# Half-turn products made one unit earlier, and their loads and stack copies issued ahead of the layer-0 row copies

## The chip, the cores and the metric

The kernel runs on one core of one Trainium2 chip. The metric is the device time of one execution in microseconds. The core has TensorE (PE), VectorE (DVE), ScalarE (ACT), GpSimd (POOL) and SyncE (SP); in this kernel SP issues nearly all direct transfers, one after the other, and GpSimd issues the gathers.

## What is computed

1024 samples each pick one row of 64 numbers out of each of 32 tables. Two layers of pairwise products follow, whose sums over the 64 numbers go through a small three-layer network. Cut to what matters here:

```python
def _cin_layer(h, x0, W, b):
    z = einsum('bhd,bmd->bhmd', h, x0).reshape(bsz, H * M, d)
    return relu(einsum('bcd,oc->bod', z, W) + b[None, :, None])
out0 = _cin_layer(e, e, W0, b0)            # e: (1024, 32, 64), out0: (1024, 128, 64)
direct1 = _cin_layer(out0[:, :64, :], e, W1, b1)
z = concatenate([out0[:, 64:, :], direct1], axis=1).sum(-1)
h = maximum(concatenate([z, dense_ctx], 1) @ W_top1 + b_top1, 0)
h = maximum(h @ W_top2 + b_top2, 0)
y = h @ W_top3
```

In layer 0 a pair of fields (m, n) and the pair (n, m) have the same product, so the kernel forms each once and adds the two weights.

## The kernel before

The samples are cut into 64 blocks of 16; a block has 16 x 64 = 1024 columns. The program is a software pipeline over 64 steps: in step c the engines work on layer 1 of block c and on layer 0 of block c + 1. A step has five units in this order (`FULL_STEP`): layer 1 unit 0, the layer-0 unit, and layer 1 units 1, 2 and 3. For each unit VectorE forms 128 x 4096 products (L442 for layer 1, L454 in two halves for layer 0), ScalarE rounds a part of them to a high part (L686), VectorE subtracts to get the low part (L464), and TensorE multiplies the products by the weights: first the columns left whole, then the split ones, one unit later (both L536).

**Operands.** The gathered rows are stored into a DRAM tensor `xs` (L257, L258), and read back: as `rot`, four tiles in which each field meets the next ones in a ring (L274), as `base`, each field repeated four times (L285), and as the halves `turn_a` and `turn_b` (L266, L268). Layer 1 needs the rows of out0 (after its relu, `act0`, L701) spread over the partitions in the same pattern: this is `spread_hidden`, six transfers from SBUF to SBUF into `hid` (L310), here called the row copies. `hid` has two buffers, used in turn.

**Half turn.** The products of fields 16 apart don't fit the four rotated tiles. They go a way of their own: VectorE forms `turn` (L421, `make_turn`), ScalarE its high part (L693, `high_turn`), VectorE the low part `turn_lo` (L427, `low_turn`); four transfers put the parts one below the other in `stack` (L323, `copy_stack`), and TensorE opens the layer-0 sum with two matmuls on it (L598, `turn_pairs`). They stand right ahead of the layer-0 unit's whole columns in TensorE's order. The half turn for block c + 2 is prepared in step c and used in step c + 1.

**Order.** Each engine has its list of instructions written out by hand, and works through it in order; semaphores tie the lists together. On VectorE and ScalarE the number `TURN_AT` says behind which unit of a step `make_turn` and `high_turn` stand; `low_turn` stands behind the unit after that. SP's list for step c holds, in this order: the rotated loads of block c + 2, the store of block c + 3, the base load of c + 2, the row copies of c + 1, the half-turn loads of c + 3, and the stack copies of c + 2. The waits that matter below: the rotated loads wait until the step before has formed its last product (L291); the base load waits for the step's layer-0 product (L281); the half-turn loads wait until the store of block c + 3 has landed (L264); the row copies wait for the relu of block c + 1 (L302), which itself waits until TensorE is through with that block's layer 0; the stack copies wait for `turn_lo` (L319) and until TensorE has used the stack of the block before (L320).

Of the kernel before, what the change touches and what calls it, by code (L numbers as in the profile page):

```python
# [20 lines left out]
NB = B // BS  # L21
# [23 lines left out]
FULL_STEP = [(1, 0), (0, 0), (1, 1), (1, 2), (1, 3)]  # L45
LAST_STEP = [(1, 0), (1, 1), (1, 2), (1, 3)]
L0_POS = FULL_STEP.index((0, 0))
TURN_AT = 2
TOP1_AT, TOP2_AT = 2, 3


# [12 lines left out]
def unit_index(k, pos):  # L64

    return k * US + (UNITS0 + pos)


def at(c, j):

    return c if j is None else j * BODY + c
# [12 lines left out]
def build_tower(nc, table, ids, field_row, half_scale, w0_direct, w0_mirror, w0h_direct, w0h_mirror, w1,  # L84
# [8 lines left out]
    with ctx:  # L93
# [132 lines left out]
        def steps(eng, step):  # L226

            for c in range(HEAD_STEPS):
                step(c, None)
            with eng.Fori(0, (NB - HEAD_STEPS - TAIL_STEPS) // BODY) as j:  # L230
                for c in range(HEAD_STEPS, HEAD_STEPS + BODY):
                    step(c, j)
            for c in range(NB - TAIL_STEPS, NB):
                step(c, None)

        def wait(eng, s, value):

            if not isinstance(value, int) or value > 0:
                eng.wait_ge(s, value)

        def work_out(eng, *values):

            for value in values:
                if not isinstance(value, int):
                    eng.compute_val(value)

        @block.sync
        def _(sp):
            sp.dma_start(ids_sb[:, :], ids).then_inc(ids_in, 16)
            sp.dma_start(row_of_field[:, :], field_row).then_inc(ids_in, 16)  # L250
            def store(c, j):

                k, g, nth = at(c, j), c % 2, nth_of(c, j, 2)
                sp.wait_ge(gather_done[g], nth * 64)
                lower = xs[k, 0:F, :].rearrange("m (b c) -> (m b) c", c=4 * D)
                upper = xs[k, F:F + HALFTURN, :].rearrange("m (b c) -> (m b) c", c=4 * D)
                sp.dma_start(lower, gathered[g][:, :]).then_inc(store_done[g], 16)  # L257
                sp.dma_start(upper, gathered[g][0:HALFTURN * 4, :]).then_inc(store_done[g], 16)  # L258

            def load_turn(c, j):  # L260

                k, b, nth = at(c, j), c % 2, nth_of(c, j, 2)
                work_out(sp, nth * 32, k - 1)
                sp.wait_ge(store_done[b], nth * 32)  # L264
                wait(sp, turn_made, k - 1)
                sp.dma_start(turn_a[b][:, :],  # L266
                             xs[k, 0:HALFTURN, :].rearrange("m (c n) -> (m c) n", n=CN)).then_inc(turn_loaded[b], 16)
                sp.dma_start(turn_b[b][:, :],  # L268
                             xs[k, HALFTURN:F, :].rearrange("m (c n) -> (m c) n", n=CN)).then_inc(turn_loaded[b], 16)
# [6 lines left out]
            def load_base(c, j):  # L276

                k, b, nth = at(c, j), c % 2, nth_of(c, j, 2)
                done = 1 if j is None and c == 1 else unit_index(k - 2, L0_POS) + 1
                work_out(sp, done, nth * 32)  # L280
                wait(sp, prod_ready, done)  # L281
                sp.wait_ge(store_done[b], nth * 32)
                first = xs[k, 0:F, :]
                src = bass.AP(tensor=first.tensor, offset=first.offset, ap=[[N, F], [0, R], [1, N]])
                sp.dma_start(base[:, 0, :], src).then_inc(base_loaded, 16)  # L285

            def load_rots(c, j):

                k, r, b, nth = at(c, j), c % ROTS, c % 2, nth_of(c, j, 2)
                work_out(sp, unit_index(k - ROTS + 1, 0), nth * 32)  # L290
                wait(sp, prod_ready, unit_index(k - ROTS + 1, 0))  # L291
                sp.wait_ge(store_done[b], nth * 32)
                load_rot(k, r, 0, head_loaded)
                load_rot(k, r, 1, head_loaded)
                load_rot(k, r, 2, tail_loaded)
                load_rot(k, r, 3, tail_loaded)

            def spread_hidden(c, j):

                k, b = at(c, j), c % 2  # L300
                work_out(sp, k + 1, unit_index(k - 1, 0))
                sp.wait_ge(act0_ready, k + 1)  # L302
                wait(sp, prod_ready, unit_index(k - 1, 0))
                for h in range(NHT):
                    s, q = h // 2, h % 2
                    for dst, src, rows_ in (((0, 0, F),) if q == 0 else
                                            ((0, HALFTURN, HALFTURN), (HALFTURN, 0, HALFTURN))):
                        rows_sb = act0[b][F * s + src:F * s + src + rows_, :]
                        part = rows_sb.ap[0][0]
                        sp.dma_start(  # L310
                            hid[b][R * dst:R * (dst + rows_), h, :],
                            bass.AP(tensor=rows_sb.tensor, offset=rows_sb.offset, ap=[[part, rows_], [0, R], [1, N]]),
                        ).then_inc(hid_loaded[b][h], 16)

            def copy_stack(c, j):

                k, b = at(c, j), c % 2
                work_out(sp, k + 1, k)
                sp.wait_ge(turn_lo_ready, k + 1)  # L319
                wait(sp, stack_used, k)  # L320
                for g in range(4):
                    rows_of_part = stack[g * HALFTURN:(g + 1) * HALFTURN, :].bitcast(fp32)
                    sp.dma_start(rows_of_part.rearrange("m (c n) -> m c n", n=CN),  # L323
                                 (turn_hi, turn_lo)[g % 2][b][:, :].bitcast(fp32)).then_inc(stack_loaded, 16)
# [25 lines left out]
            def step(c, j):  # L350
                if c + 2 < NB:
                    load_rots(c + 2, j)
                if c + 3 < NB:
                    store(c + 3, j)
                if c + 2 < NB:
                    load_base(c + 2, j)
                if c + 1 < NB:
                    spread_hidden(c + 1, j)
                if c + 3 < NB:
                    load_turn(c + 3, j)  # L360
                if c + 2 < NB:
                    copy_stack(c + 2, j)

            steps(sp, step)

            sp.wait_ge(zeroed, 2)
# [46 lines left out]
        def _(dve):  # L413
            nc.vector.memset(pooled0[:, :], 0.0).then_inc(zeroed, 1)

            def make_turn(c, j):

                k, b, nth = at(c, j), c % 2, nth_of(c, j, 2)
                dve.wait_ge(turn_loaded[b], nth * 32)
                wait(dve, turn_lo_ready, k)  # L420
                nc.vector.tensor_tensor(turn[:, :], turn_a[b][:, :], turn_b[b][:, :], ALU.mult).then_inc(turn_made, 1)  # L421

            def low_turn(c, j):
                k, b = at(c, j), c % 2
                wait(dve, stack_loaded, (k - 1) * 64)
                dve.wait_ge(turn_hi_ready, k + 1)
                nc.vector.tensor_tensor(turn_lo[b][:, :], turn[:, :], turn_hi[b][:, :].bitcast(fp32),  # L427
                                        ALU.subtract).then_inc(turn_lo_ready, 1)
# [68 lines left out]
            def step(c, j):  # L497
# [8 lines left out]
                for pos, x in enumerate(order):  # L506
# [9 lines left out]
                    before = x, slot, sslot  # L516
                    if pos == TURN_AT and c + 2 < NB:
                        make_turn(c + 2, j)
                    if pos == TURN_AT + 1 and c + 2 < NB:
                        low_turn(c + 2, j)  # L520
# [6 lines left out]
        def _(pe):  # L527
# [56 lines left out]
            def split_part(x, index, slot, sslot, acc):  # L584
                _, parts = terms_of(x, slot, sslot)
                used = [term[0] for term in parts]
                pe.wait_ge(lo_ready, index + 1)
                for n, term in enumerate(parts):
                    mm = add_up(acc, term, start=False,
                                stop=x in ((0, 0), (1, NHT - 1)) and term[0] not in used[n + 1:])  # L590
                mm.then_inc(prod_used, 1)
# [89 lines left out]
        def _(act):  # L681
            def high_part(index, slot, sslot, x):
                act.wait_ge(prod_ready, index + 1)
                wait(act, prod_used, index - RING + 1)
                c = slice(0, SPLIT_COLS[x])
                nc.scalar.copy(prod_hi[slot][:, c],  # L686
                               split_prod[sslot].rearrange("p t n -> p (t n)")[:, c]).then_inc(hi_ready, 1)

            def high_turn(c, j):
                k, b = at(c, j), c % 2  # L690
                act.wait_ge(turn_made, k + 1)
                wait(act, stack_loaded, (k - 1) * 64)
                nc.scalar.copy(turn_hi[b][:, :], turn[:, :]).then_inc(turn_hi_ready, 1)  # L693
# [55 lines left out]
            def step(c, j):  # L749
# [3 lines left out]
                for pos, x in enumerate(order):  # L753
                    slot, sslot = slots(c, pos)
                    high_part(unit_index(k, pos), slot, sslot, x)
                    if pos == TURN_AT and c + 2 < NB:
                        high_turn(c + 2, j)
# [87 lines left out]
```

## Time and profile before

| what | value |
|---|---|
| median of 3 runs | 2381.66 us (2379.29 to 2382.44) |
| the profiled execution | 2376.79 us |
| its span, first to last instruction | 2375.0 us |
| TensorE busy | 2197.2 us, 93% of the span |
| VectorE busy | 2030.8 us, 86% |
| ScalarE busy | 1292.2 us, 54% |
| GpSimd busy | 791.0 us, 33% |
| transfers | 351.77 MB, 148 GB/s in the mean |

The share of busy time is a mean over a loop that repeats some 35.8 us. A wait that TensorE or SP has once per step shows best in a timeline of one or two steps; the steps around 1000 us are taken below. The granted clock is TensorE's: 1.00 stands for 2.4 GHz, 0.50 for 1.2 GHz.

### The profile page before, as it was taken

The numbers are of one execution on the slowest core, as the hardware profiler recorded it, in microseconds if no ns is written. First come the engines' busy times: TensorE is split into PE (matmuls) and PEld (weight loads), VectorE is DVE, ScalarE is ACT, GpSimd is POOL, SyncE is SP. The second block draws the span as 40 slices with busy tenths as digits, with TensorE's granted clock in tenths as the row PEclk, the third lists the DMA queues.
The fourth block names the chain that finished last, engine by engine and source line by source line (L and its number), as shares of the span: only waits on it lengthen the run. The fifth ranks groups of instructions, "written<-read, shape, count | busy, mean of one in ns | idle before, by whom it ended". The sixth has DMA issues, their size and how long they took to land.

```text
span 2375.0 us, 24387 instructions
## 1 busy us (share of the span) xinstructions
PE 2197.2 (93%) x6536; PEld 1225.0 (52%) x6536; DVE 2030.8 (86%) x842; ACT 1292.2 (54%) x4689; POOL 791.0 (33%) x325
## 2 busy tenths in 40 slices
PE   2999999999999999999999999999999999999999
PEld 1455555555555555555555555555555555555554
DVE  2898888898888898888898898889998898888883
ACT  1366465465465565565565565565565565565564
POOL 4334334334334234234244244243244244242000
PEclk8999999999999999999999999999999999999999
DMA  6576566666666666666666666666766765665640
GB/s 178 154 167 142 151 154 146 159 154 147 159 144 151 164 145 151 164 136 154 169 136 153 170 132 152 164 140 155 174 136 152 171 135 148 172 136 151 158 87 19
DMA packets 165073, 351.77 MB, mean 148 GB/s; under 512 B 24737, under 2 KB 86433, under 8 KB 164866
## 3 DMA queue, kind: packets, MB, share of 16 engines
q1 hardware_dynamic: 156802, 342.61, 60.7%
q0 software_dynamic: 8192, 8.40, 1.4%
q14 instruction: 66, 0.54, 0.1%
q8 instruction: 13, 0.21, 0.0%
HBM read 187.34 MB, written 12.59 MB: 84 GB/s over the span
## 4 chain that ended last, share of the span: by engine, by line
SPq 45%; PE 42%; DMA 7%; ACT 3%; issue 3%; DVE 0%; POOL 0%; ACTq 0%; POOLq 0%
PE out L536 38%; SPq L310 32%; DMA stack<-turn_lo 7%; SPq L323 5%; SPq L268 4%; SPq L266 3%; ACT act L701 3%; PE out L598 2%; PE out L644 1%; DMA hid<-act 0%; POOL gathered L397 0%; DMA gathered<-table,idx_now 0%; DVE prods L442 0%; ACTq L700 0%; PE out L633 0%
## 5 line engine op out<-in xcount | busy, mean ns | idle before, releaser
L536 PE MATMUL out<-prods,w_sb 128*128 128x512 f32 (+1 forms) x3072 | 1413.2, 608 | 65.9 <-DVE prods L442 42.0
L442 DVE TENSOR_TENSOR prods<-rot,hid 128x4096 f32<-128x4096 f32 x256 | 1132.0, 4422 | 227.0 <-issue 125.1
L686 ACT CAST prod_hi<-prods 128x2048 fp32r<-128x2048 f32 (+2 forms) x320 | 512.9, 1603 | 873.2 <-PE out L536 574.1
L536 PEld LDWEIGHTS out<-prods,w_sb 128*128 128x128 f32 x3072 | 592.0, 196 | 752.8 <-issue 684.0
L397 POOL DMA_INDIRECT gathered<-table,idx_now x256 | 635.9, 2484 | 94.7 <-issue 72.0
L464 DVE TENSOR_TENSOR prod_lo<-prods,prod_hi 128x2048 fp32r<-128x2048 f32 (+2 forms) x320 | 612.4, 1914 | 52.1 <-ACT prod_hi L686 52.1
L384 POOL COPY idx_now<-rows 128x4 int32 (+1 forms) x64 | 154.3, 2410 | 1276.9 <-DMA xs<-gathered 1261.4
L536 PE MATMUL out<-prod_hi,w_hi 128*128 128x512 f32 (+1 forms) x1088 | 456.3, 495 | 0.0
L536 PE MATMUL out<-prod_hi,w_lo 128*128 128x512 f32 (+1 forms) x1088 | 340.0, 389 | 0.0
L536 PE MATMUL out<-prod_lo,w_hi 128*128 128x512 f32 (+1 forms) x1088 | 339.7, 388 | 0.0
L723 ACT ACTIVATE out<-out,b_sb 128x64 f32<-128x64 f32 x1024 | 294.8, 291 | 13.3 <-PE out L536 8.4
L454 DVE TENSOR_TENSOR prods<-rot,base 128x2048 f32<-128x2048 f32 x128 | 287.3, 2285 | 8.8 <-DMA rot<-xs 8.8
L710 ACT ACTIVATE out<-out,b_sb 64x64 f32<-64x64 f32 x1024 | 277.2, 271 | 4.1
L536 PEld LDWEIGHTS out<-prod_hi,w_hi 128*128 128x128 f32 x1088 | 201.3, 189 | 130.9 <-issue 106.7
L536 PEld LDWEIGHTS out<-prod_lo,w_hi 128*128 128x128 f32 x1088 | 200.4, 188 | 60.2 <-issue 15.6
L536 PEld LDWEIGHTS out<-prod_hi,w_lo 128*128 128x128 f32 x1088 | 199.7, 188 | 46.6
L723 ACT ACTIVATION_READ_ACCUMULATOR out<-out,b_sb 128x1 f32 x1024 | 214.6, 210 | 0.0
L710 ACT ACTIVATION_READ_ACCUMULATOR out<-out,b_sb 64x1 f32 x1024 | 198.0, 193 | 2.2
L598 PE MATMUL out<-stack,w_stack 64*128 64x512 f32 x128 | 47.1, 447 | 109.6 <-DMA stack<-turn_lo 109.6
L701 ACT ACTIVATE act<-out,b_sb 64x1024 f32<-64x1024 f32 x64 | 70.9, 1109 | 141.6 <-PE out L536 141.6
L598 PEld LDWEIGHTS out<-stack,w_stack 64*128 64x128 f32 x128 | 19.0, 186 | 138.3 <-DMA stack<-turn_lo 120.6
L421 DVE TENSOR_TENSOR turn<-turn_a,turn_b 128x128 f32<-128x128 f32 x64 | 18.2, 284 | 8.7 <-DMA turn_b<-xs 8.7
(38 smaller groups left out, 126.3 us busy)
## 6 DMA issues: line engine op xcount, KB each, us to landing
rot<-xs SPq DMA_DIRECT2D x256, 512.0 KB, 6.3
hid<-act SPq DMA_DIRECT2D x128, 512.0 KB, 7.8
hid<-act SPq DMA_DIRECT2D x256, 256.0 KB, 7.7
base<-xs SPq DMA_DIRECT2D x64, 512.0 KB, 6.6
xs<-gathered SPq DMA_DIRECT2D x64, 128.0 KB, 6.0
stack<-turn_hi SPq DMA_DIRECT2D x128, 64.0 KB, 2.5
stack<-turn_lo SPq DMA_DIRECT2D x128, 64.0 KB, 2.4
gathered<-table,idx_now POOLq DMA_INDIRECT x256, 5.4
```

The source lines that it names most:

```text
L310: sp.dma_start(hid[b][R * dst:R * (dst + rows_), h, :], bass.AP(tensor=rows_sb.tensor, offset=rows_sb.offset, ap=[[part, rows_], [0, R], [ ...
L323: sp.dma_start(rows_of_part.rearrange("m (c n) -> m c n", n=CN), (turn_hi, turn_lo)[g % 2][b][:, :].bitcast(fp32)).then_inc(stack_loaded, 16)
L384: nc.gpsimd.tensor_copy(idx_now[g][:, :], rows[:, bass.ds(k * 4, 4)]).then_inc(idx_ready, 1)
L397: nc.gpsimd.indirect_dma_start(out=gathered[g][:, s * D:(s + 1) * D], out_offset=None, in_=table, in_offset=bass.IndirectOffsetOnAxis(ap=i ...
L442: nc.vector.tensor_tensor(out_ap, tiles[:, :, :].rearrange("p (a t) n -> p a t n", a=2), factor.to_broadcast([P, NT, N]).rearrange("p (a t ...
L454: a = nc.vector.tensor_tensor(dst, rot[r][:, first:first + 2, :], base[:, 0:1, :].to_broadcast([P, 2, N]), ALU.mult)
L464: nc.vector.tensor_tensor(prod_lo[slot][:, c], split_prod[sslot].rearrange("p t n -> p (t n)")[:, c], prod_hi[slot][:, c].bitcast(fp32), A ...
L536: return nc.tensor.matmul(acc[:, at_col:at_col + z.shape[-1]], w, z, start=start, stop=stop)
L686: nc.scalar.copy(prod_hi[slot][:, c], split_prod[sslot].rearrange("p t n -> p (t n)")[:, c]).then_inc(hi_ready, 1)
L701: nc.scalar.activation(act0[b][0:HID, :], out0[0:HID, :], ACT.Relu, bias=b0_sb[0:HID, 0:1]).then_inc(act0_ready, 1)
L710: a = nc.scalar.activation(out0[HID:P, c], out0[HID:P, c], ACT.Relu, bias=b0_sb[HID:P, 0:1], accum_out=sums0[HID:P, s:s + 1])
L723: a = nc.scalar.activation(out1[b][:, c], out1[b][:, c], ACT.Relu, bias=b1_sb[:, 0:1], accum_out=sums1[:, s:s + 1])
```

## The change

Two things are edited. `TURN_AT` goes from 2 to 1, so that on VectorE `make_turn` stands behind the layer-0 unit (unit 1) and `low_turn` behind unit 2, and on ScalarE `high_turn` behind unit 1. And in SP's list of a step the row copies go to the end, behind the half-turn loads and the stack copies. The lists ahead of the loop (blocks 0 and 1) stay.

```diff
-TURN_AT = 2
+TURN_AT = 1
...
                 if c + 2 < NB:
                     load_base(c + 2, j)
-                if c + 1 < NB:
-                    spread_hidden(c + 1, j)
                 if c + 3 < NB:
                     load_turn(c + 3, j)
                 if c + 2 < NB:
                     copy_stack(c + 2, j)
+                if c + 1 < NB:
+                    spread_hidden(c + 1, j)
```

On SP, one step in the middle of the program, before (ISA and REGISTER_ALU rows are address arithmetic; `hid<-act` are the row copies):

```order
L258 DMA xs<-gathered 64x256
L245 REGISTER_ALU
L285 DMA base<-xs 128x1x1024
L310 DMA hid<-act_1 128x1x1024
L310 DMA hid<-act_1 64x1x1024 x2
L310 DMA hid<-act_1 128x1x1024
L310 DMA hid<-act_1 64x1x1024 x2
L266 DMA turn_a<-xs 128x128
L268 ISA
L268 DMA turn_b<-xs 128x128
L323 DMA stack<-turn_hi 16x8x128
L323 DMA stack<-turn_lo 16x8x128
```

The same place after:

```order
L258 DMA xs<-gathered 64x256
L245 REGISTER_ALU
L285 DMA base<-xs 128x1x1024
L266 DMA turn_a<-xs 128x128
L268 ISA
L268 DMA turn_b<-xs 128x128
L323 DMA stack<-turn_hi 16x8x128
L323 DMA stack<-turn_lo 16x8x128
L323 DMA stack<-turn_hi 16x8x128
L323 DMA stack<-turn_lo 16x8x128
L310 DMA hid<-act_1 128x1x1024
L310 DMA hid<-act_1 64x1x1024 x2
```

The six half-turn transfers now stand between the base load and the first row copy.

On VectorE, from the layer-0 product of one step on, before (`prods<-rot,base` is the layer-0 product, `turn` the half-turn product, `turn_lo` its low part):

```order
L454 TENSOR_TENSOR prods<-rot,base 128x2048 x2
L462 REGISTER_ALU
L464 TENSOR_TENSOR prod_lo<-prods,prod_hi 128x2048
L510 ISA
L442 TENSOR_TENSOR prods<-rot,hid 128x4096
L462 REGISTER_ALU
L464 TENSOR_TENSOR prod_lo<-prods,prod_hi 128x512
L419 ISA
L421 TENSOR_TENSOR turn<-turn_a,turn_b 128x128
L442 TENSOR_TENSOR prods<-rot,hid 128x2x2048
```

The same place after:

```order
L454 TENSOR_TENSOR prods<-rot,base 128x2048 x2
L462 REGISTER_ALU
L464 TENSOR_TENSOR prod_lo<-prods,prod_hi 128x2048
L419 ISA
L421 TENSOR_TENSOR turn<-turn_a,turn_b 128x128
L510 ISA
L442 TENSOR_TENSOR prods<-rot,hid 128x4096
L462 REGISTER_ALU
L464 TENSOR_TENSOR prod_lo<-prods,prod_hi 128x512
L239 REGISTER_ALU
L426 REGISTER_ALU
L427 TENSOR_TENSOR turn_lo<-turn,turn_hi 128x128
```

The half-turn product stands one layer-1 product earlier, and the low part where the half-turn product stood.

## Rows read from the trace of the kernel before

**Rows 1.** The page's first line: length of the span.
```profile
span 2375.0 us, 24387 instructions
```

**Rows 2.** Layer-0 relu, 75 to 2310 us: count, ns min/median/max, first and last start.
```profile
L701 ACT ACTIVATE act<-out,b_sb x63: 1108/1108/1111, 79.6 to 2300.0; 64x1024 f32<-64x1024 f32 x63
```

**Rows 3.** The page's chain that ended last, share of the span by line.
```profile
PE out L536 38%; SPq L310 32%; DMA stack<-turn_lo 7%; SPq L323 5%; SPq L268 4%; SPq L266 3%; ACT act L701 3%; PE out L598 2%; PE out L644 1%; DMA hid<-act 0%; POOL gathered L397 0%; DMA gathered<-table,idx_now 0%; DVE prods L442 0%; ACTq L700 0%; PE out L633 0%
```

**Rows 4.** The same chain in order of time: start us, us, what.
```profile
1011.64 1.12 ACT act L701
...
1012.77 0.59 SPq L310
...
1025.22 1.33 SPq L266
...
1030.03 2.38 DMA stack<-turn_lo
...
1032.45 0.72 PE out L598 x2
```

**Rows 5.** Waits, 75 to 2310 us: engine, line, releaser, total us, times, longest.
```profile
PE out L598 <- DMA stack<-turn_lo: 98.8, 62, 2.5
...
PE out L536 <- DVE prods L442: 28.6, 61, 0.7
```

**Rows 6.** TensorE's timeline: start us, us, operation, count [idle before it, releaser].
```profile
998.37 6.28 PE L536 MATMUL out<-prods,w_sb 128*128 128x512 f32 x14
...
1024.83 3.70 PE L536 MATMUL out<-prods,w_sb 128*128 128x512 f32 x8 [0.30 <-DVE prods L442]
...
1032.45 0.72 PE L598 MATMUL out<-stack,w_stack 64*128 64x512 f32 x2 [1.47 <-DMA stack<-turn_lo]
1033.10 7.97 PE L536 MATMUL out<-prods,w_sb 128*128 128x512 f32 x14
```

**Rows 7.** Stretches: us, each engine's busy us (count), granted clock, DMA share, GB/s.
```profile
0.00:75.00 75.00, 27.15 (x54) 12.44 (x55) 28.88 (x24) 12.42 (x42) 24.22 (x31) 0.84 0.68 184
...
1033.00:1034.00 1.00, 1.00 (x3) 0.49 (x3) 1.00 (x2) 1.00 (x9) 0.00 (x0) 1.00 1.09 332
1034.00:1035.00 1.00, 1.00 (x3) 0.36 (x2) 1.00 (x1) 0.33 (x3) 0.00 (x0) 0.50 0.89 209
...
1037.00:1038.00 1.00, 1.00 (x3) 0.31 (x3) 1.00 (x2) 0.00 (x0) 0.00 (x0) 0.80 1.06 340
...
1042.00:1049.40 7.40, 7.40 (x24) 4.19 (x23) 7.10 (x4) 3.21 (x3) 6.63 (x4) 1.00 0.02 4
```

**Rows 8.** The core's span and mean granted clock.
```profile
core 0: 2375.0 us, clock 0.973
```

**Rows 9.** VectorE's timeline.
```profile
1020.35 4.42 DVE L442 TENSOR_TENSOR prods<-rot,hid 128x4096 f32<-128x4096 f32 x1 [1.37 <-DMA hid<-act]
...
1026.62 4.49 DVE L454 TENSOR_TENSOR prods<-rot,base 128x2048 f32<-128x2048 f32 x2
...
1038.17 0.28 DVE L421 TENSOR_TENSOR turn<-turn_a,turn_b 128x128 f32<-128x128 f32 x1
...
1048.10 0.28 DVE L427 TENSOR_TENSOR turn_lo<-turn,turn_hi 128x128 fp32r<-128x128 f32 x1
```

**Rows 10.** GpSimd's timeline: it resumes when the store has landed.
```profile
1041.47 4.17 POOL L384 COPY idx_now<-rows 128x4 int32 x1 [21.68 <-DMA xs<-gathered]
```

**Rows 11.** SP's timeline: start us, us of issue, line, transfer, count.
```profile
1012.77 12.28 SPq L310 DMA_DIRECT2D hid<-act  x6
...
1030.03 0.60 SPq L323 DMA_DIRECT2D stack<-turn_lo  x1
1030.86 2.84 SPq L274 DMA_DIRECT2D rot<-xs  x4
...
1034.53 0.94 SPq L258 DMA_DIRECT2D xs<-gathered  x1
```

**Rows 12.** SP's own waits, 75 to 2310 us.
```profile
SPq L310 <- ACT act L701: 771.9, 63, 16.8
```

**Rows 13.** ScalarE's timeline.
```profile
1043.96 1.90 ACT L686 CAST prod_hi<-prods 128x2048 fp32r<-128x2048 f32 x1 [9.63 <-PE out L536]
```

## Prediction

> **What bounds the kernel now.** I read the page first, then the chain of waits, then the engines' waits, then timelines of two neighbouring steps. The span is 2375.0 us [rows 1]. The long middle is a loop: the layer-0 relu (L701) runs 63 times from 79.6 to 2300.0 [rows 2], so 62 steps take 2220.4 us, 35.81 us each. Only these steps are touched; prologue and tail keep their order.
>
> The chain does not run along TensorE alone: SP's issue of the row copies (L310) holds 32% of it and the stack copy another 7% [rows 3]. In order of time [rows 4] the reader sees one turn of it: relu from 1011.64, row copies issued from 1012.77, half-turn loads from 1025.22, last stack copy issued at 1030.03 and landed 2.38 us later, half-turn matmuls (L598) at 1032.45, and then TensorE's work up to the next relu. The half-turn pair waits for nothing but its place in SP's queue. Between 75 and 2310 us TensorE waits 98.8 us in 62 waits for it, 1.59 us each, against 28.6 us in 61 waits for the first layer-1 product [rows 5].
>
> The wait has a second price. After the 1.47 us wait at 1032.45 [rows 6], the granted clock is 1.00 in the microsecond from 1033, 0.50 from 1034, and 0.80 as a mean in the one from 1037 [rows 7]: from 2.4 to 1.2 GHz and back. The layer-0 product's 14 matmuls take 7.97 us there and 6.28 us one step earlier [rows 6], 1.69 us more. Over the run the mean clock is 0.973 [rows 8]: 0.027 x 2375 = 64 us lost. The first 75 us, at 0.84 [rows 7], hold 0.16 x 75 = 12 of them. The other 52 us are about 31 such drops, so every second wait pays one.
>
> **The change part by part.** *Queue order.* In each step two half-turn loads and four stack copies move ahead of six row copies. Nothing is added or removed. TensorE's wait goes if the stack lands before TensorE arrives; it now would land about a full row-copy block earlier, many us to spare. Gain: 98.8 us of waits, and with them the drops that follow them, 52 us. Together 151 us, 2.43 us a step, leaving 33.4 us a step.
>
> *What is late next.* TensorE would reach the pair at 1032.45 - 1.47 = 1030.98; the pair takes 1033.10 - 1032.45 = 0.65, so the layer-0 product is wanted at 1031.63 [rows 6]. VectorE has it at 1026.62 + 4.49 = 1031.11 [rows 9]. It is ready 0.52 us early: hidden, though narrowly. The first layer-1 product remains a bound: row copies issued at 1012.77 [rows 4], landed when VectorE starts at 1020.35, after 1.37 us idle [rows 9], and TensorE waits 0.30 us for it [rows 6], 28.6 us in all [rows 5]. That loop, relu to copies to product to TensorE to relu, contains both the removed wait and the removed drop, so it shortens by the same 2.43 us and its remaining wait neither grows nor shrinks as long as the row copies start and land as late after the relu as now. The sum hangs on this.
>
> *Do the row copies still start with the relu?* SP now waits ahead of them for two things. First turn_lo: the half-turn product moves one unit up and the low part takes the place that the product has now, 1038.17 [rows 9], plus the 0.28 us of the product made earlier: ready at 1038.7, 25.9 us after the row copies' start at 1012.77 [rows 4]. Today it is made at 1048.10 [rows 9]. Second, the half-turn loads wait for the store of the same step. Today that landed just before GpSimd resumed at 1041.47 [rows 10], at most 28.7 us after the copies' start. After it little moves: from 1042 to 1049.40 the DMA share is 0.02 [rows 7]. With the six issues gone from behind the row copies, the rotated loads (L274) can be issued about 5.7 us earlier, at once after the copies' 12.3 us instead of at 1030.86 [rows 11]; so the store behind them lands between 28.7 - 5.7 = 23.0 and 28.7 us after the copies' start. The six moved issues took from 1025.22 [rows 4] to 1030.03 + 0.60 [rows 11], 5.4 us, with row copies still draining; in an emptied queue less. So all six end between 28.5 us (the loads gone by 25.9, when turn_lo is ready, then four issues of 0.60 and their gaps) and 28.7 + 5.4 = 34.1 us, and the next relu ends one step after the last, at 33.4. The row copies start from 0 to 0.7 us late. I take 0: the low end is the one that the earlier loads point to; the other end costs 62 x 0.7 = 43 us and stays in the range. Today SP idles ahead of L310 for 771.9 us in 63 waits, 12.3 us each [rows 12]: this is the cover for the moved issues. Gone, it would cost up to 5.4 us a step.
>
> *Moved half-turn operations.* VectorE's 0.28 us product and 0.28 us low part stay once a step; the product delays the second layer-1 product by 0.28 us and the low part the third, which today waits for TensorE anyway. ScalarE's high part (L693) now stands after the layer-0 cast and waits for the half-turn product, some 2 us after that cast; the pooling behind it slips, but ScalarE then idles 9.63 us before its next cast [rows 13]. Zero for both. The product's operands are loaded more than half a step earlier than now, so VectorE doesn't wait for them.
>
> **Sum.** The profiled execution took 2376.79 us, 1.79 more than its span. 2376.79 - 98.8 - 52 = 2226. The median of the runs shown is 4.9 above that execution, so 2231.
>
> **A rule to weigh.** From 1042 to 1049.40 us the DMA share is 0.02 [rows 7], so the row copies today enter an empty queue. The Trainium skill (DMA: Bandwidth & Descriptors, Queues, rings and completion order) says that each DMA engine consumes the descriptors of one ring in order. By that, what is put ahead of the row copies and hasn't drained is paid by their landing, one to one; it speaks against the change, and the second rival is what it would do.
>
> **The rivals.**
> *The clock drops stay*, now after the wait for the first product or another. Then only the waits go: 2381.7 - 98.8 = 2283. Against it: in the stretch seen the drop follows the 1.47 us wait, and the 0.30 us wait shortly before left the clock at 1.00.
> *The row copies land later* because the six moved transfers, 384 KB, are still ahead of them in the queue. Bounds: 0, and all of it at the row copies' own rate, 2 MB in 12.28 us [rows 11], so 2.4 us a step or 146 us, which would leave the time as it was, 2377. Near the early end of the store's landing they have drained. I price the case at 1.0 us a step, 62 us: 2293.
> *The row copies start late; slower.* The place is the half-turn loads' wait for the store, with the row copies behind it. If the four rotated loads, now right behind the row copies, are held as long in issue as those are (12.28 us for the same 2 MB), they end at 1025.1 + 12.3 = 1037.4; a store issued 1 us later and landing within 6.5 us (today 1041.47 less its issue at 1034.53 [rows 10, 11] bounds it by 6.9) is there at 1044.9, 32.1 us after the copies' start, and with 5.4 us of issues SP is free at 37.5 instead of 33.4: 4.1 us late, less the 2.43 gained, 1.7 x 62 = 105: 2487. It decides from 2.43 us of lateness, so from a store that lands 33.4 + 2.43 - 5.4 = 30.4 us after the copies' start. Against it: today's is 28.7 with the loads issued later.
> *More than forecast.* If the row copies land earlier in a quieter queue by 0.5 us, TensorE's last wait of 28.6 us goes too: 2203.
>
> **How the numbers follow.** Forecast 0.66 (2231, its own span 2231 to 2274 by the 43 us bound); drops stay 0.07 (2283); late landing 0.13 (2293); late start 0.06 (2487); more than forecast 0.08 (2203). The range 2203 to 2295 holds all but the late start and the far part of the late landing, over 8 in 10 with what I can't see. A measurement of this kernel tells about 0.2% from no change: faster 0.92, within it 0.02 (a late landing near its bound), slower 0.06.
>
> **What would show it.** Right: the half-turn pair without a wait; granted clock about 0.995 over the run; the step between relus 33.4 us; row copies issued within 0.1 us of the relu's end; stack copies issued 3 us or more ahead of it; the chain running over L310, the row copies' landing and L442. Wrong: SP's row copies starting after the relu by more than 0.1 us (a late store), their first landing more than 7.6 us after issue, TensorE waiting for the layer-0 product (the 0.52 us gone), or half-clock stretches that remain.

## The result, and the profile after

| | before | after |
|---|---|---|
| median of the runs | 2382.05 us (2379.29 to 2383.53, 4 runs) | 2225.55 us (2223.33 to 2226.56, 4 runs) |
| ratio, 95% interval | | 0.9343 [0.9327, 0.9359] |
| profiled execution, its span | 2376.79 us, 2375.0 us | 2225.2 us, 2223.4 us |
| mean granted clock | 0.973 | 0.994 |

The forecast was 2231 us, in a range of 2203 to 2295.

The page of the changed kernel: span, TensorE's and VectorE's busy time, and the chain that ended last by line.

```profile
span 2223.4 us, 24387 instructions
...
PE 2144.3 (96%) x6536; PEld 1208.0 (54%) x6536; DVE 2019.5 (91%) x842; ACT 1298.9 (58%) x4689; POOL 1239.5 (56%) x325
...
PE out L536 56%; DMA hid<-act 21%; DVE prods L442 13%; ACT act L701 3%; PE out L598 2%; PE out L644 1%; SPq L310 1%; DMA stack<-turn_lo 0%; POOL gathered L397 0%; DMA gathered<-table,idx_now 0%; DVEq L239 0%; ACTq L700 0%; SPq L323 0%; PE out L633 0%; PE out L647 0%
```

SP's issue of the row copies held 32% of the chain [rows 3] and now holds 1%. Their landing and the product that waits for it take its place. In order of time, one turn of the loop:

```profile
980.36 1.12 ACT act L701
...
981.50 7.38 DMA hid<-act
...
989.10 4.44 DVE prods L442
...
993.58 6.16 PE out L536 x20
999.75 0.66 PE out L598 x2
1000.40 13.15 PE out L536 x37
...
1013.84 1.12 ACT act L701
```

From relu to relu this is 33.48 us. Over the loop the relu's group gives 62 steps in 2068.6 us, 33.36 us each, against 35.81 before [rows 2]:

```profile
L701 ACT ACTIVATE act<-out,b_sb x63: 1108/1108/1109, 79.8 to 2148.4; 64x1024 f32<-64x1024 f32 x63
```

The waits between 75 and 2160 us, to be held against [rows 5] and [rows 12]: first those of the engines, then SP's own.

```profile
DVE prods L442 <- DMA hid<-act: 88.2, 63, 1.6
...
PE out L536 <- DVE prods L442: 30.9, 61, 0.7
```

```profile
SPq L310 <- ACT act L701: 309.4, 63, 20.7
SPq L266 <- DMA xs<-gathered: 286.2, 61, 6.1
SPq L323 <- DVE turn_lo L427: 59.3, 59, 6.0
```

TensorE's 98.8 us at the half-turn pair have no row any more, and its wait at the first layer-1 product, 28.6 us before, is 30.9. SP now spends its idle time in three places, but the last of them is still the wait for the relu, 309.4 us in 63 waits: in each step SP is ready before the relu is.

Where SP is in a step is seen in its timeline (to be read beside [rows 11]):

```profile
981.50 12.39 SPq L310 DMA_DIRECT2D hid<-act  x6
994.75 3.53 SPq L274 DMA_DIRECT2D rot<-xs  x4
...
999.28 0.59 SPq L258 DMA_DIRECT2D xs<-gathered  x1
...
1005.46 0.34 SPq L266 DMA_DIRECT2D turn_a<-xs  x1
...
1007.44 0.65 SPq L323 DMA_DIRECT2D stack<-turn_hi  x1
...
1009.44 0.60 SPq L323 DMA_DIRECT2D stack<-turn_lo  x1
1014.97 12.52 SPq L310 DMA_DIRECT2D hid<-act  x6
```

The last stack copy is issued by 1010.04; the relu ends at 1013.84 + 1.12 = 1014.96, and the row copies start 0.01 us later. On TensorE the pair now follows the split columns at once; columns as in [rows 6]:

```profile
993.58 3.70 PE L536 MATMUL out<-prods,w_sb 128*128 128x512 f32 x8 [0.57 <-DVE prods L442]
...
999.12 0.63 PE L536 MATMUL out<-prod_hi,w_lo 128*128 128x512 f32 x2
999.67 0.73 PE L598 MATMUL out<-stack,w_stack 64*128 64x512 f32 x2
1000.33 6.28 PE L536 MATMUL out<-prods,w_sb 128*128 128x512 f32 x14
```

The 14 matmuls of the layer-0 product take 6.28 us, as in the undisturbed step of [rows 6]. The clock stays up: 1.00 over the loop, where [rows 7] showed stretches at 0.50. The columns are those of [rows 7]:

```profile
0.00:75.00 75.00, 29.42 (x54) 13.01 (x55) 28.99 (x25) 12.72 (x43) 24.14 (x31) 0.82 0.69 184
75.00:2125.00 2050.00, 2019.40 (x6206) 1144.53 (x6204) 1932.06 (x798) 1236.28 (x4471) 1215.36 (x294) 1.00 0.68 163
```

What is lost of the clock, 0.006 x 2223.4 = 13 us, is the start's 0.18 x 75 = 13.5 us.

### The profile page after: what moved, and what is told of

Its sections match the earlier page's. It is cut to its first block, busy times and chain, and to the rows that moved or that the text cites. A ratio compares the mean times of both kernels' runs of the same rounds, so it can differ in the third digit from the quotient of the medians.

```text
span 2223.4 us, 24387 instructions
## 1 busy us (share of the span) xinstructions
PE 2144.3 (96%) x6536; PEld 1208.0 (54%) x6536; DVE 2019.5 (91%) x842; ACT 1298.9 (58%) x4689; POOL 1239.5 (56%) x325
## 4 chain that ended last, share of the span: by engine, by line
PE 59%; DMA 22%; DVE 13%; ACT 3%; issue 1%; SPq 1%; POOL 0%; DVEq 0%; ACTq 0%; POOLq 0%
PE out L536 56%; DMA hid<-act 21%; DVE prods L442 13%; ACT act L701 3%; PE out L598 2%; PE out L644 1%; SPq L310 1%; DMA stack<-turn_lo 0%; POOL gathered L397 0%; DMA gathered<-table,idx_now 0%; DVEq L239 0%; ACTq L700 0%; SPq L323 0%; PE out L633 0%; PE out L647 0%
## 5 line engine op out<-in xcount | busy, mean ns | idle before, releaser
L536 PE MATMUL out<-prods,w_sb 128*128 128x512 f32 (+1 forms) x3072 | 1364.8, 590 | 68.4 <-DVE prods L442 44.3
L442 DVE TENSOR_TENSOR prods<-rot,hid 128x4096 f32<-128x4096 f32 x256 | 1131.1, 4418 | 107.1 <-DMA hid<-act 104.1
L384 POOL COPY idx_now<-rows 128x4 int32 (+1 forms) x64 | 711.5, 11116 | 706.0 <-DMA xs<-gathered 690.7
L536 PEld LDWEIGHTS out<-prods,w_sb 128*128 128x128 f32 x3072 | 575.2, 191 | 723.6 <-issue 652.8
L397 POOL DMA_INDIRECT gathered<-table,idx_now x256 | 527.2, 2060 | 81.1 <-issue 68.7
L693 ACT CAST turn_hi<-turn 128x128 fp32r<-128x128 f32 x64 | 19.1, 298 | 120.5 <-DVE turn L421 120.5
```

What stands on the lines that cost most here:

```text
L384: nc.gpsimd.tensor_copy(idx_now[g][:, :], rows[:, bass.ds(k * 4, 4)]).then_inc(idx_ready, 1)
L397: nc.gpsimd.indirect_dma_start(out=gathered[g][:, s * D:(s + 1) * D], out_offset=None, in_=table, in_offset=bass.IndirectOffsetOnAxis(ap=i ...
L442: nc.vector.tensor_tensor(out_ap, tiles[:, :, :].rearrange("p (a t) n -> p a t n", a=2), factor.to_broadcast([P, NT, N]).rearrange("p (a t ...
L536: return nc.tensor.matmul(acc[:, at_col:at_col + z.shape[-1]], w, z, start=start, stop=stop)
```

## The experiments

**One edit alone: the product made earlier.** The kernel before with one line changed:

```diff
-TURN_AT = 2
+TURN_AT = 1
```

> The kernel before with TURN_AT = 1 alone; SP's queue stays as it was. Theory (the queue order makes the wait): turn_lo is ready one unit earlier, but the stack copies still stand behind six row copies, so TensorE's wait at the half-turn pair stays at 1.6 us a step (99 us in all), the granted clock at 0.973, the time at 2382 us, plus or minus 5. Rival (the wait came from turn_lo being made late): the wait goes, 2226 to 2283 us.

Measured: 2383.03 us, ratio 0.9995 [0.9985, 1.0005], mean clock 0.972. The wait at the pair is where it was (waits, 75 to 2310 us):

```profile
PE out L598 <- DMA stack<-turn_lo: 100.9, 62, 2.5
```

An earlier `turn_lo` is worth nothing while its copies stand behind the row copies.

**The other edit alone: the queue's order.**

```diff
-                if c + 1 < NB:
-                    spread_hidden(c + 1, j)
                 if c + 3 < NB:
                     load_turn(c + 3, j)
                 if c + 2 < NB:
                     copy_stack(c + 2, j)
+                if c + 1 < NB:
+                    spread_hidden(c + 1, j)
```

> The kernel before with the row copies moved to the end of SP's list alone; TURN_AT stays 2. Theory: turn_lo is made some 0.8 us before the relu's end, so SP is still issuing four stack copies (2.6 us) when the relu ends and the row copies start about 1.8 us late. The wait at the pair goes, but 1.8 us a step come back at the first layer-1 product: 2226 + 62 x 1.8 = 2337 us, up to 2390 if the clock falls after that wait as it did after the other. Rival (the queue order alone is enough): 2226 us, row copies issued right at the relu's end.

Measured: 2404.42 us, ratio 1.009 [1.0074, 1.0107]: 0.9% slower than before, and 14 us above the upper figure expected. The timelines of ScalarE, VectorE and SP in one step:

```profile
1022.52 1.11 ACT L701 ACTIVATE act<-out,b_sb 64x1024 f32<-64x1024 f32 x1 [1.98 <-PE out L536]
```

```profile
1022.58 0.28 DVE L427 TENSOR_TENSOR turn_lo<-turn,turn_hi 128x128 fp32r<-128x128 f32 x1
```

```profile
1022.89 0.65 SPq L323 DMA_DIRECT2D stack<-turn_hi  x1
...
1025.59 12.38 SPq L310 DMA_DIRECT2D hid<-act  x6
```

`turn_lo` is there at 1022.86, the relu ends at 1023.63, and the row copies start at 1025.59, 1.96 us late. TensorE no longer waits at the pair, but pays at the first layer-1 product, and the clock falls after that wait too: the trace has 38 half-clock stretches between 85 and 2330 us, each behind such a wait. The waits from 75 to 2330 us, and the core's span with its mean clock:

```profile
PE out L536 <- DVE prods L442: 143.1, 62, 3.2
```

```profile
core 0: 2400.8 us, clock 0.968
```

Against the changed kernel's span of 2223.4 us: 143.1 - 30.9 = 112 us of waits, and 0.032 x 2400.8 = 77 us of lost clock less 13, 64 us. 2223.4 + 112 + 64 = 2399, measured 2400.8. So each of the two edits alone brings nothing or harm, and together they bring 6.6%: the queue's order takes the wait away, the earlier product keeps it from coming back in front of the row copies.

**The clock's share.** The second term of the sum, 52 us, was to be measured by itself: TensorE is given work during its wait, and the wait stays.

```diff
                     if x[0] == 0:
+                        for _ in range(3):
+                            nc.tensor.matmul(spare[:, 0, :], w0_sb[:, 0, :],
+                                             w0_sb[:, :, :].rearrange("p t o -> p (t o)"), start=True, stop=True)
                         turn_pairs(k + 1)
```

> The kernel before with three 512-column matmuls on static operands (their result is not used) ahead of each half-turn pair, so that TensorE works through most of its 1.6 us wait; nothing else moves. Theory (the drops of the clock come from that wait): the pair still starts when the stack lands, but the clock stays at 1.00 in the loop, and the 52 us of half-clock work go: 2330 us, 2322 to 2342. Rival (the drops have another cause, or cost nothing): 2382 us, with the clock at 0.973.

Measured: 2384.81 us, ratio 1.0005 [0.9995, 1.0015], with a mean clock of 0.995. The clock is the theory's, the time the rival's. But the filler was mis-sized; TensorE's timeline:

```profile
997.68 0.63 PE L536 MATMUL out<-prod_hi,w_lo 128*128 128x512 f32 x2
998.15 2.74 PE L662 MATMUL spare<-w_sb 128*128 128x512 f32 x6
1000.82 0.73 PE L598 MATMUL out<-stack,w_stack 64*128 64x512 f32 x2
```

Each call is two instructions, and the six push the pair back: it starts at 1000.82, 2.51 us after the work ahead of the filler ends at 997.68 + 0.63 = 998.31, in place of a wait of 1.59 us in the mean. Some 0.9 us a step, 57 us in all, were added, about as much as the clock gave back. The run decides nothing, so a shorter filler followed:

```diff
                     if x[0] == 0:
+                        for cols in (NT * O, 192):
+                            nc.tensor.matmul(spare[:, 0, 0:cols], w0_sb[:, 0, :],
+                                             w0_sb[:, :, :].rearrange("p t o -> p (t o)")[:, 0:cols],
+                                             start=True, stop=True)
                         turn_pairs(k + 1)
```

> The kernel before with less filler than in the first filled run, whose three fp32 matmuls are six TensorE instructions and took 2.57 us a step, one more than the 1.59 us wait: now two calls, of 512 and 192 columns, about 1.2 us. Theory (the drops come from the wait and cost 52 us): the pair starts when the stack lands, the clock stays at 1.00 in the loop, the step loses what the drops cost: 2330 us, 2322 to 2342. Rival (the drops cost nothing by themselves, since the loop over SP's queue takes up what TensorE gains): 2382 us with the clock near 0.995.

Measured: 2328.27 us, ratio 0.9779 [0.9761, 0.9796]. The pair still waits for the stack, for the 0.4 us that the filler leaves, and the clock holds. Who waited for the stack tile, 75 to 2310 us (us, times), and the core's mean clock:

```profile
  PE out L598: 26.4, 61
```

```profile
core 0: 2325.3 us, clock 0.996
```

The runs of before beside it have a median of 2381.12 us: 2381.12 - 2328.27 = 53 us, for the 52 forecast. Work that computes nothing made this kernel 2.2% faster, by keeping the clock at 2.4 GHz behind the wait.

**Is there slack in the loop that is left?** The changed kernel with two more transfers ahead of the row copies:

```diff
                 sp.wait_ge(act0_ready, k + 1)
                 wait(sp, prod_ready, unit_index(k - 1, 0))
+                for n in range(2):
+                    sp.dma_start(extra[2 * k + n, :, :], w0_sb[:, 0, :]).then_inc(extra_out, 16)
```

> The changed kernel with two extra 64 KB transfers, from a weight tile to an unused DRAM tensor, issued behind the wait for the relu and ahead of the six row copies in each step. Theory (the loop relu, row copies, first layer-1 product, TensorE has no slack): the row copies start 1.2 us later and land 1.2 to 2.0 us later, TensorE's wait for that product grows by as much, 62 x 1.2 to 2.0 = 74 to 124 us: 2300 to 2350 us, more if the clock falls. Rival (TensorE itself is the bound and the copies have room): 2226 to 2245 us.

Measured: 2327.19 us, ratio 0.9768 [0.9752, 0.9784], in the expected span. ScalarE's relu, then SP, in one step, and TensorE's wait from 75 to 2250 us (lines of this kernel):

```profile
1026.64 1.11 ACT L705 ACTIVATE act<-out,b_sb 64x1024 f32<-64x1024 f32 x1 [2.42 <-PE out L540]
```

```profile
1027.93 0.92 SPq L307 DMA_DIRECT2D extra<-w_sb  x2
1028.91 12.55 SPq L314 DMA_DIRECT2D hid<-act  x6
```

```profile
PE out L540 <- DVE prods L446: 103.1, 62, 2.4
```

The row copies start 1028.91 - 1027.75 = 1.16 us late, and TensorE's wait grows by (103.1 - 30.9) / 62 = 1.16 us a step, 72 us in all. The clock, at 0.987, adds 30 - 13 = 17 us. 2223.4 + 72 + 17 = 2312, for the 2316.0 us of this execution's span; the two executions about the median show a clock of 0.984. The loop has no slack: this delay of the row copies was paid one to one, and once more through the clock.

**Does the wait for the store cost anything?** The changed kernel with the half-turn loads behind the row copies:

```diff
-                if c + 3 < NB:
-                    load_turn(c + 3, j)
                 if c + 2 < NB:
                     copy_stack(c + 2, j)
                 if c + 1 < NB:
                     spread_hidden(c + 1, j)
+                if c + 3 < NB:
+                    load_turn(c + 3, j)
```

> The changed kernel with the half-turn loads put back behind the row copies; only the stack copies stay ahead of them. SP then doesn't wait for the store ahead of the row copies. Theory (that wait ends some 8 us before the relu and costs nothing): 2226 us, plus or minus 5, TensorE without a wait at the half-turn pair, row copies at the relu's end in both. Rival (the store's wait sometimes holds the row copies, or the loads in front take queue time from them): 5 to 40 us faster.

Measured: 2225.65 us beside the changed kernel's 2225.55. The store lands early enough, and whether the two loads stand ahead of the row copies or behind them makes no difference that these runs can tell.

**A version that beats both.** If half a microsecond a step is left at the first layer-1 product, TensorE needn't wait for the whole of it: its whole columns use the first two tiles alone. The changed kernel with that product in two instructions, each with its semaphore:

```diff
...
+                for first, dst in ((0, whole_prod[slot]), (2, split_prod[sslot])):
+                    a = nc.vector.tensor_tensor(dst, tiles[:, first:first + 2, :],
+                                                factor.to_broadcast([P, 2, N]), ALU.mult)
+                    a.then_inc(half_ready if first == 0 else prod_ready, 1)
...
-                pe.wait_ge(prod_ready, index + 1)
+                if x == (1, 0):
+                    pe.wait_ge(half_ready, k + 1)
+                else:
+                    pe.wait_ge(prod_ready, index + 1)
```

> The changed kernel with the first layer-1 product of each step made in two instructions of two tiles, as the layer-0 product is; TensorE starts its whole columns behind the first. Theory (after the change the loop over the row copies is the bound by half a us a step, and TensorE itself comes next): TensorE may start about 2.1 us earlier, its 0.5 us wait at that product goes, 31 us over the loop: 2195 us, 2188 to 2203. Rival (another wait ends as late, such as the layer-0 product on VectorE, which has 0.5 us to spare): 2215 to 2230 us.

Measured: 2205.9 us, ratio to before 0.9257 [0.9234, 0.928]: between the two figures expected. The wait moved on to the layer-0 product (waits, 75 to 2140 us, lines of this kernel):

```profile
PE out L546 <- DVE prods L463: 21.4, 54, 0.6
```

This is the product that the prediction had found 0.52 us early; TensorE, which is half a microsecond earlier now, finds it late. The listed waits alone, 30.9 - 21.4 = 9.5 us, don't give the 2225.55 - 2205.9 = 19.7 us gained: a wait costs more than the idle time that is listed for it, as matmuls overlap. In the changed kernel 1.19 us pass from the start of the last two split matmuls to the start of the whole columns, of which 0.57 are listed as waiting; here the same two starts are 0.46 us apart:

```profile
992.39 0.63 PE L536 MATMUL out<-prod_hi,w_lo 128*128 128x512 f32 x2
993.58 3.70 PE L536 MATMUL out<-prods,w_sb 128*128 128x512 f32 x8 [0.57 <-DVE prods L442]
```

```profile
1018.98 0.63 PE L546 MATMUL out<-prod_hi,w_lo 128*128 128x512 f32 x2
1019.44 3.60 PE L546 MATMUL out<-prods,w_sb 128*128 128x512 f32 x8
```

So the next run lets TensorE start on the first half of that one too:

```diff
-                    if isinstance(index, int) and index == 0 and first == 0:
+                    if first == 0:
                         a.then_inc(opening_ready, 1)
...
+                elif x == (0, 0):
+                    pe.wait_ge(opening_ready, k + 2)
...
                 for n, term in enumerate(whole):
+                    if x == (0, 0) and n == SPLIT_FROM * HALVES:
+                        pe.wait_ge(prod_ready, index + 1)
```

> The version with the first layer-1 product in halves, and TensorE now also starts the layer-0 unit's whole columns of the first two tiles behind the first half of that product. Theory (after the first wait went, the 21.4 us at the layer-0 product are the last one): they go as well, 2206 - 21 = 2185 us, 2180 to 2192, with TensorE waiting under 3 us in the loop. Rival (the wait moves on to a product or a low part further down, since VectorE is busy 95% of the loop): 2198 to 2206 us.

Measured: 2181.22 us, ratio to before 0.9157 [0.914, 0.9174], in the span expected. The stretch from 75 to 2075 us (columns as in [rows 7]):

```profile
75.00:2075.00 2000.00, 2000.00 (x6193) 1147.54 (x6192) 1927.06 (x857) 1228.75 (x4445) 1114.74 (x294) 1.00 0.70 167
```

TensorE is busy for 2000.00 of 2000 us at a clock of 1.00. No wait of TensorE is left to remove in the loop; to make it shorter, TensorE's own work has to shrink.

## Why the prediction held, and where it was off

- **What bounds the kernel: held.** The pair waited for its place in SP's queue. The single edits show it from both sides: with the queue as it was the wait is 98.8 us with `turn_lo` in its old place and 100.9 with it a unit earlier; with the queue changed it is gone in both.
- **98.8 us of waits: held.** No wait at the pair is left in the loop.
- **52 us of clock: held**, 53 us in the run that put filler into most of the wait. The trace of before has 30 half-clock stretches between 85 and 2310 us, each behind a wait at the pair; about 31 were worked out. The rival in which the drops stay falls with that run and with the clock of the changed kernel. The first filler, too long by 0.9 us, hid the gain behind work of its own.
- **The sum: held.** 151 us were forecast on the profiled executions, 2376.79 - 2225.2 = 151.6 us were found; the step is 33.36 us for the 33.4 worked out. That it came within 1 us is in part luck: the listed waits and the clock give 98.8 - (30.9 - 28.6) + (64 - 13) = 147.5 us, and the other 4 stand in no listed wait. The 5 us by which the median missed are the offset that was added for the median of before, which the changed kernel's runs don't have: 2225.55 stands beside a profiled 2225.2.
- **The row copies start with the relu: held.** `turn_lo` was put at 25.9 us after the copies' start, the store's landing at 23.0 to 28.7, the end of the moved issues at 28.5 to 34.1. Against the copies' start at 981.50, SP's half-turn loads, which wait for the store, start at 1005.46, 24.0 us after it; `turn_lo` is ready at 1007.41, 25.9 us after; the last issue ends at 1010.04, 28.5 us after. The low end was taken, and it came. The slower rival needed the rotated loads held for 12.3 us; they took 3.53.
- **The row copies land later: did not happen.** From issue to VectorE's start it was 7.58 us, and is 989.10 - 981.50 = 7.60 in the turn shown and 7.64 in the next; the landing itself takes 7.38 us in the chain. The Trainium skill's ring order (DMA: Bandwidth & Descriptors, Queues, rings and completion order) had nothing left to act on, since the last moved transfer is issued 4.9 us ahead and lands in 2.5 us in the median. With 128 KB directly ahead of them, in the run with two more transfers, VectorE started 7.74 us after the issue of the row copies in one step, so there, too, it was the issue that cost.
- **The layer-0 product, 0.52 us early: held,** (0.46 us in the step shown, ready at 999.87 for 1000.33) and was the next bound once TensorE gained half a microsecond more.
- **Off: GpSimd.** The working left it out, and its busy time went from 791.0 to 1239.5 us. It cost nothing, for the reason below, but no step of the prediction had looked.
- **Off: two sizes in the experiments.** The queue's order alone was put at up to 2390 us; it took 2404, the clock costing 64 us where the upper figure had 52. The first product in halves was put at 2195 and gave 2206, since the layer-0 product's 0.5 us came due, which the rival named.

## What to carry to other kernels

Look at what stands behind a large transfer in a queue that one engine works through in order. Here six small transfers cost next to nothing ahead of the row copies, and behind them they cost TensorE 1.59 us a step; but they must be ready before the large one is, or they hold that up, as the queue's order alone showed. Price a wait on TensorE with the work behind it: here each 1.59 us of waiting cost 0.8 us more in half-clock matmuls, and filler work gave that part back. After a wait is removed, list how early each remaining operand is: here the one with 0.5 us to spare was the next bound.

## What the runs showed of the hardware that was not expected

GpSimd copies four indices per partition (L384) before each group of gathers. This copy took 2.4 us in the mean before and takes 11.1 after:

```profile
L384 POOL COPY idx_now<-rows 128x4 int32 (+1 forms) x64 | 711.5, 11116 | 706.0 <-DMA xs<-gathered 690.7
```

One of them in GpSimd's timeline, and VectorE's next pause:

```profile
1005.77 12.56 POOL L384 COPY idx_now<-rows 128x4 int32 x1 [11.42 <-DMA xs<-gathered]
```

```profile
1013.86 4.42 DVE L442 TENSOR_TENSOR prods<-rot,hid 128x4096 f32<-128x4096 f32 x1
1018.88 2.29 DVE L464 TENSOR_TENSOR prod_lo<-prods,prod_hi 128x2048 fp32r<-128x2048 f32 x1 [0.59 <-ACT prod_hi L686]
```

VectorE works without a gap up to 1018.28 and pauses; the copy ends at 1018.33. All 57 copies between 90 and 2050 us end within 0.05 us of such a pause's start. Before, VectorE had twice as many pauses of over 0.1 us, four a step, and 45 of 55 copies waited for the end of one running instruction only. The Trainium skill (SBUF — State Buffer, Who interferes with whom and Summary: rules for kernel authors) says that a VectorE instruction with two SBUF inputs contends with a GpSimd instruction that reads SBUF, and that the second to issue blocks until the first finishes. The trace agrees that it blocks, and shows that here it blocks through a whole run of VectorE's instructions, not for one: between 1005.77 and 1018.33 five of them begin and end. A pause is not always needed: with the queue's order alone, 45 of 54 copies end about 0.05 us after an L442 product ends, though VectorE's next instruction has begun by then. One of them, GpSimd and then VectorE:

```profile
1049.92 0.59 POOL L384 COPY idx_now<-rows 128x4 int32 x1 [26.44 <-DMA xs<-gathered]
```

```profile
1046.05 4.42 DVE L442 TENSOR_TENSOR prods<-rot,hid 128x4096 f32<-128x4096 f32 x1
1050.39 0.68 DVE L464 TENSOR_TENSOR prod_lo<-prods,prod_hi 128x512 fp32r<-128x512 f32 x1
```

Which end of a VectorE instruction lets GpSimd in stays open. The longer copy was free in this kernel because the gathers run ahead: SP has no wait for them in the loop. That VectorE's second input is what holds the copy is read from the coincidence of the times; no run took that input away.
